# A vision tower's memory layer on one core: three dense and five gathered heads instead of four and four, in 48 slots

## The chip, the cores and the metric

The kernel runs on one core of a Trainium2 chip. The metric is the device time of one launch, in microseconds, on that core; the number compared is the median over runs.

## The reference, cut to what matters

Each of 64 images is handled alone: 4x4 patches are pooled and attended to (256 tokens of 64 channels), a two-way selective scan follows, and then a layer that looks its keys and values up in a large table. The last is what the change is about:

```python
q = (x @ Wq_pk).reshape(b, n, 2, 8, 32)          # two halves, 8 heads
sim = einsum('pbnhd,pkhd->pbnhk', q, pk_keys)    # 64 keys a half
scores, idx = top_k(sim, 16)                     # 16 of 64, both halves
score = scores[0][..., :, None] + scores[1][..., None, :]
index = idx[0][..., :, None] + 64 * idx[1][..., None, :]
final_scores, pk = top_k(score, 16)              # 16 of 256 pairs
w = softmax(final_scores)
k, v = weighted sums of 16 rows of keys_table / values_table
# then causal attention over the 256 tokens with these k and v, 8 heads, and Wo
```

So every token and head picks 16 of 4096 table rows (128 numbers each, key and value) and their weights; a head's keys and values are weighted sums of these rows.

## The kernel before, in words

**Two ways to form a head's keys and values.** Heads 0 to 3 are *dense*: the whole table of the head (4096 rows) is multiplied by a weight matrix that is zero but for the chosen rows. Heads 4 to 7 are *gathered*: GpSimd fetches the chosen rows by indirect DMA, and TensorE sums them with their weights. A *unit* is one head and one half (128) of the tokens; DU = 8 dense units, GU = 8 gathered ones.

**Slots.** An image takes one period of 64 slots (SLOTS, L39), 16 for each dense head. In slot s TensorE (period, L931) issues the first product half of slot s-2 (product_part, L841), the exponents of s-1 (exponents, L866: two matmuls of 512 columns, the second after ScalarE's relu), the second product half, a part of the gathered sums (gather_sums, L876), the overs of s (overs, L856: one matmul of 512 columns, with what is to be masked), one step of attention and the slot's pieces. ScalarE does a relu (over_limit, L1110) and an exponential (weights, L1115) in each slot. Attention has eight turns an image, one a head, of eight slots each (order in WINDOW, L47); three turns are carried over into the next image's period (CARRIED, L48). VectorE's negmax of a turn waits for TensorE's scores.

**Pieces.** FIRST (L68), SECOND (L131) and OWN (L185) are written by hand: a row is a slot, `v.T3` is piece T3 on VectorE, p is TensorE and a ScalarE. FIRST runs two images ahead (patches, scan), SECOND one ahead (scores, top 16, lists), OWN in the image's own period. Every engine goes through its pieces in this order and waits at semaphores. The names that matter: kv0 to kv11 patch projections; dc0 to dc7 decays on ScalarE; B, sf/sb and C the scan on VectorE (operands of 1024 columns); S0 to S7 the sums of the scan on TensorE; y, g, bk the gate and output of the scan; T0 to T19 the first top 16; G and L the second top 16 of gathered and dense units; R0 to R7 turn the positions found for a unit into table rows (two operations of 800 columns, L1527 and L1530); tr0 and tr1 turn lists and weights onto partitions; wb0 and wb1 spread the weights (spread_weights, L1608); A0, A1, hi, re, mi, lo split the dense scores into three bf16 parts; e0 to e7 write one-hot counts (VectorE L1600 and L1605, TensorE L837, 16 matmuls).

**Lists.** A group is four units, two heads, 64 lists of 128 rows (HALF; GROUPS = 2). When R3 or R7 is done, VectorE writes the group's rows twice beside each other (L1536), TensorE transposes rows and weights through bank big_b (L805, L806), VectorE casts the rows to integers (L1543) and ScalarE copies the weights (L1087). tr0 stands in slot 58 of the period before, tr1 in slot 11 of the image's own.

**Gathers.** gather_image (L619) on GpSimd:

```python
for u in range(PARTS):                                    # 16 parts
    if u % 8 == 0:
        pool.wait_ge(rows_ready, b * GROUPS + (u // 8 + 1))
    wait(pool, summed, b * PARTS + (u - RING + 1))        # ring of 4 parts
    for j in range(PART):                                 # 8 gathers of 128 rows
        pool.indirect_dma_start(out=gath[:, u % RING, j, :], ...)
```

That is 128 gathers an image. A gathered list is summed by a matmul with 8 columns (L885), two instructions each, two lists a slot, into the second half of dense_ps. The number of images, heads and tokens fixes the rest.

**SyncE's queue** (L584) goes through even slots: tile loads (load_tile, L546: 256 KB of the table and 192 KB of split scores each, four slots ahead of their use), at slot 2 and 58 the stores of split scores, at 12 the load of a coming image (2 MB), at 24 the output, at 28 the scan's states (stored, then broadcast to all partitions, 4 x 512 KB), at 38 to 46 four more of these.

## Time and profile before

| | us |
|---|---|
| median of 3 runs | 15221.16 |
| lowest and highest run | 15214.16, 15280.85 |
| the profiled execution's own time | 15298.9 |
| its span, first to last instruction | 15296.7 |
| busy in the span: TensorE, VectorE | 13707.7, 10056.9 |
| busy in the span: ScalarE, GpSimd | 8425.0, 9137.4 |

The profile records one execution. A busy time is the union of an engine's instructions; the ends of matmuls are modelled. "Waited for" names what released an engine after an idle stretch. "Issue" is time in which nothing that the profile shows was waited for. The granted clock is TensorE's share of its full speed.

### The profile page before, as it was taken

To read this page: it belongs to the slowest core of one execution; us is meant where nothing else is said; L and a number is where in the kernel's file an instruction comes from. 1 tells how busy PE (TensorE), PEld (TensorE's weight loads), DVE (VectorE), ACT (ScalarE), POOL (GpSimd) and SP (SyncE) were. 2 spreads that over 40 slices of the span, in tenths; PEclk is the share of its full clock that TensorE was granted. 3 is DMA by queue.
4 is the path that set the end of the run, shared out by engine and by line. 5 is a ranking of instruction groups with operands and counts; after the bars stand their busy time and mean duration, and the time that the engine had idled before them with its cause. 6 is when DMAs were issued, how large, how long until landed. Compare 5 with 4: busy or idle time off the path is not lost.

```text
span 15296.7 us, 269394 instructions
## 1 busy us (share of the span) xinstructions
PE 13707.7 (90%) x75331; PEld 10221.7 (67%) x76604; DVE 10056.9 (66%) x36782; ACT 8425.0 (55%) x18054; POOL 9137.4 (60%) x8196
## 2 busy tenths in 40 slices
PE   4989999999999999999989989999899998999999
PEld 3666666666666666666666666666666666666666
DVE  6666666666666666666666666666666666666663
ACT  2555555555555555555555555555555555555555
POOL 1666566665665666556665665666555656566656
PEclk7999899999998999998999998999899899999999
DMA  2555554545554545445454454454544545455544
GB/s 78 133 135 130 130 135 126 138 127 132 134 131 127 132 128 136 125 129 132 125 139 125 134 138 123 129 138 127 132 124 131 134 122 139 125 133 135 128 126 123
DMA packets 1555960, 1975.92 MB, mean 129 GB/s; under 512 B 264638, under 2 KB 1054270, under 8 KB 1546046
## 3 DMA queue, kind: packets, MB, share of 16 engines
q1 hardware_dynamic: 1292094, 1418.19, 35.0%
q0 software_dynamic: 262144, 537.40, 14.0%
q8 instruction: 760, 12.45, 0.4%
q14 instruction: 962, 7.88, 0.2%
HBM read 1881.20 MB, written 73.40 MB: 128 GB/s over the span
## 4 chain that ended last, share of the span: by engine, by line
PE 72%; DMA 10%; DVE 7%; issue 4%; ACT 4%; SPq 2%; ACTq 0%; DVEq 0%
PE bank L849 22%; DMA moving<-keyspace 9%; PE bank L885 7%; PE bank L752 7%; PE bank L863 5%; PE bank L871 5%; PE bank L874 4%; PE bank L837 3%; PE bank L699 3%; PE bank L915 2%; DVE decay L1403 2%; PE bank L900 2%; PE bank L907 2%; PE bank L792 2%; ACT over L1113 2%
## 5 line engine op out<-in xcount | busy, mean ns | idle before, releaser
L628 POOL DMA_INDIRECT gath<-in_table_dram,rowsT x8192 | 9137.2, 1115 | 6108.8 <-issue 2387.4
L849 PE MATMUL bank<-weight,rowtab 128*128 128x256 f32 x16384 | 5446.0, 416 | 480.1 <-ACT weight L1119 230.6
L1119 ACT ACTIVATE weight<-bank 128x512 f32<-128x512 f32 x4096 | 2437.3, 595 | 3030.3 <-PE bank L874 1983.5
L849 PEld LDWEIGHTS bank<-weight,rowtab 128*128 128x128 f32 x16384 | 3057.4, 204 | 1466.4 <-issue 881.8
L1113 ACT ACTIVATE over<-bank,seventeen 128x512 bf16<-128x512 f32 x4096 | 2812.8, 687 | 1967.7 <-PE bank L863 1932.7
L885 PEld LDWEIGHTS bank<-spread,gath 128*128 128x128 f32 x16384 | 2652.9, 204 | 271.8
L885 PE MATMUL bank<-spread,gath 128*128 128x8 f32 x16384 | 2206.2, 243 | 0.0
L863 PE MATMUL bank<-moving,pick_b 96*128 96x512 bf16 x4096 | 1627.4, 397 | 435.9 <-DMA moving<-keyspace 435.1
L1621 DVE TENSOR_REDUCE negmax<-bank 128x1 f32<-128x128 f32 x512 | 148.8, 291 | 2339.3 <-PE bank L916 2339.3
L871 PE MATMUL bank<-moving,pick_b 96*128 96x512 bf16 x4096 | 1667.3, 407 | 0.0
L752 PE MATMUL bank<-decay,ident 128*128 128x256 f32 x4096 | 1099.2, 416 | 184.0 <-DVE decay L1413 183.9
L874 PE MATMUL bank<-over,block_b 128*128 128x512 bf16 x2823 | 1160.7, 411 | 63.2
L1403 DVE TENSOR_TENSOR_SCAN decay<-decay,wide 128x1024 f32<-128x1024 f32 x512 | 1160.7, 2282 | 13.5
L863 PEld LDWEIGHTS bank<-moving,pick_b 96*128 96x128 bf16 x4096 | 769.3, 188 | 442.7 <-issue 442.7
L752 PEld LDWEIGHTS bank<-decay,ident 128*128 128x128 f32 x4096 | 813.9, 208 | 334.5 <-issue 227.0
L874 PEld LDWEIGHTS bank<-over,block_b 128*128 128x128 bf16 x4096 | 424.5, 104 | 843.0 <-ACT over L1113 379.5
L1631 DVE SCALAR_TENSOR_TENSOR acc<-bank,rrow,acc 128x64 f32<-128x64 f32 x1024 | 242.0, 278 | 1096.3 <-issue 645.3
L1045 ACT ACTIVATE decay<-delta,a_neg 128x255 f32<-128x255 f32 x2048 | 866.0, 501 | 4.3 <-DVE mx L1388 4.3
L1600 DVE TENSOR_TENSOR onehot<-keys_b,idx_b 128x2048 bf16<-128x2048 bf16 x512 | 622.7, 1216 | 3.0 <-PE bank L837 2.9
L699 PEld LDWEIGHTS bank<-wkv,pix 128*128 128x128 f32 x4096 | 511.8, 192 | 140.6 <-issue 128.5
L1413 DVE TENSOR_TENSOR decay<-decay,wide 128x1024 f32<-128x1024 f32 x512 | 602.1, 1218 | 0.0
L699 PE MATMUL bank<-wkv,pix 128*128 128x130 f32 x4096 | 580.0, 285 | 6.0 <-ACT pix L1010 5.5
(250 smaller groups left out, 18667.0 us busy)
## 6 DMA issues: line engine op xcount, KB each, us to landing
rowtab<-in_tableD_dram SPq DMA_DIRECT2D x2048, 256.0 KB
wide<-states SPq DMA_DIRECT2D x512, 512.0 KB, 4.3
moving<-keyspace SPq DMA_DIRECT2D x2048, 128.0 KB
pix<-in_x_dram SPq DMA_DIRECT2D x128, 1024.0 KB
moving<-keyspace SPq DMA_DIRECT2D x2048, 64.0 KB
gath<-in_table_dram,rowsT POOLq DMA_INDIRECT x8192
keyspace<-split SPq DMA_DIRECT2D x256, 256.0 KB, 2.3
out_dram<-acc SPq DMA_DIRECT2D x64, 64.0 KB, 1.8
```

The lines of the kernel that those rows point to most:

```text
L628: pool.indirect_dma_start(out=gath[:, u % RING, j, :], out_offset=None, in_=table, in_offset=bass.IndirectOffsetOnAxis(ap=rowsT[k][:, g:g ...
L699: last = mm((big_a, scan_ps)[c % 2][:, (n - n0) * KVW:(n - n0 + 1) * KVW], pix[:, n * TOK + t * P:n * TOK + (t + 1) * P], wkv[:], start=Tr ...
L752: mm(scan_ps[:, r * TOK:(r + 1) * TOK], ident[:], decay[r][:, n * TOK:(n + 1) * TOK], start=(n == 0 and r == 0), stop=False, skip_group_ch ...
L849: last = mm(dense_ps[:, 0:TOK], rowtab[n % RING][:, s % 2 * 2 + half, :], weight[s % 2][:, half * TOK:(half + 1) * TOK], start=(s % 16 == ...
L863: mm(d_ps[:], pick_b[:, 1, :], moving[n % RING][:, s % 2 * 2:s % 2 * 2 + 2, :].rearrange("p j l -> p (j l)"), start=True, stop=True).then_ ...
L871: mm(z_ps[:], pick_b[:, 0, :], moving[n % RING][:, s % 2 * 2:s % 2 * 2 + 2, :].rearrange("p j l -> p (j l)"), start=True, stop=False)
L874: mm(z_ps[:], block_b[:], over[:], start=False, stop=True).then_inc(z_ready, 1)
L885: last = mm(dense_ps[:, col:col + 8], gath[:, u % RING, i, :], spread[u // 8][:, u % 8 * PART + i, :], start=False, stop=True, skip_group_ ...
L1045: last = af(decay[r][:, n * TOK + 1 - r:(n + 1) * TOK - r], delta[:, 1 - r:TOK - r], ACT.Exp, scale=a_neg[:, r * STATE + n:r * STATE + n + 1])
L1113: af(over[:], d_ps[:], ACT.Relu, scale=-1.0, bias=seventeen[:, 0:1]).then_inc(over_ready, 1)
L1119: af(weight[s % 2][:], z_ps[:], ACT.Exp).then_inc(weight_ready, 1)
L1403: ins = v.tensor_tensor_scan(d, d, j, 0.0, ALU.mult, ALU.add)
```

## The change

DENSE is 3: heads 0 to 2 are dense, 3 to 7 gathered. A period has 48 slots, an image 160 gathers in 20 parts of eight. A group is one head, two units, 32 lists; its sums stand in eight slots from SUMS[g] on, four lists a slot, in a bank of their own (sums_ps, the former big_a, whose other users move to scan_ps and misc), and ScalarE copies them out with a wait of its own (keep_gathered). Instead of tr0 and tr1, VectorE transposes 32x32 blocks from SBUF to SBUF: the rows of a group after its second R (written as integers by L1536's successor), and the weights of all five groups at once in wh. The constant own is changed to the order of partitions that this gives. R0 to R9 and wb0 to wb4 replace R0 to R7 and wb0, wb1. Attention turns take six slots, two are carried over. The dense scores are split in three sets (heads 0 and 1 of either half, head 2 with both halves); e0 to e5 replace e0 to e7, and ten onehot instructions replace twelve. SyncE stores set 0 and 1 at slot 34, set 2 at slot 12 of the image's own period, and sends the output at 14. Increments of the semaphore `held` on TensorE are dropped in most places. The schedules are written anew; the last part of FIRST, and SECOND from slot 20 on with OWN, are shown.

```diff
-DENSE = 4
+DENSE = 3
 DU = DENSE * TILES
 GU = UNITS - DU
-GROUPS = 2
-HALF = 64
-SLOTS = 64
+GH = PK_HEADS - DENSE
+SPAN = 32
+SLOTS = 16 * DENSE
 PART = 8
-PARTS = 2 * HALF * GROUPS // 2 // PART
+PARTS = GH * SPAN // PART
 RING = 4
-GLAG = 2
 BIG = 256.0
 
 
-WINDOW = (3, 6, 7, 0, 1, 4, 5, 2)
-CARRIED = 3
+SUMS = (2, 12, 21, 31, 40)
+
+
+WINDOW = (2, 7, 3, 0, 4, 5, 1, 6)
+WSLOTS = 6
+CARRIED = 2
...
+29 a.dc0
+30 a.dc1
+31 a.dc2 v.B0
+32 a.dc3 v.sf0
+33 a.dc4 v.sb0
+34 a.dc5 v.B1 v.sf1
+35 a.dc6 v.sb1
+36 a.dc7 v.B2 v.sf2
+37 v.sb2
+38 v.B3 v.sf3
+39 v.sb3
+40 v.C0
+41 p.S0 v.C1
+42 p.S1 p.S2 v.C2
+43 p.S3 v.C3
+44 p.S4 p.S5
+45 p.S6 p.S7
+46 p.y v.y
+47 p.g a.g v.g p.bk v.h2
...
+20 v.T19 v.cp a.cp v.pr0
+21 v.i v.L0 v.L1 v.L2
+22 v.L3 v.wd a.wd
+23 v.pr1 v.wx a.ln
+24 v.sel v.G0 v.A0
+25 p.A0 a.hi0
+26 v.G1 v.A1 v.re0 a.mi0
+27 v.e0 v.lo0 p.A1 a.hi1
+28 v.G2 v.re1 a.mi1
+29 v.e1 v.lo1 p.e0 a.e0
+30 v.G3 v.e2 p.e1 a.e1
+31 v.G4 p.e2 a.e2
+32 v.e3 v.wg a.wg
+33 p.e3 a.e3
+35 v.R0
+36 v.R1
+37 v.wh
+41 v.wb0 v.wb1 v.A2
+43 v.R2
+44 v.R3 v.wb2 v.R4
+45 v.R5
+46 v.R6
+47 v.R7 v.wb3
 """
 
 OWN = """
-2 v.R4
-4 v.R5
-7 v.R6
-9 v.R7
-11 p.tr1 a.tr1 v.tr1
-13 v.wb1
+2 v.wb4 v.R8
+3 v.R9
+6 v.e4
+7 p.A2 a.hi2
+8 v.re2 a.mi2
+9 v.lo2 v.e5 p.e4 a.e4
+10 p.e5 a.e5
 """
+
+
+LOAD_X, STORE_OUT, STORE_2, STORE_0, STORE_1, STORE_BC = 12, 14, 12, 34, 34, 28
+LOAD_C = (36, 38, 40, 42)
...
-        own[p, p % 64 // 16 * 2 + p // 64] = 1.0
+        own[p, p % 32 // 16 * 4 + p // 32] = 1.0
...
-        z_ps, d_ps, dense_ps, att_ps, big_a, big_b, scan_ps, misc = bank
+        z_ps, d_ps, dense_ps, att_ps, sums_ps, big_b, scan_ps, misc = bank
...
-                    if u % 8 == 0:
-                        pool.wait_ge(rows_ready, b * GROUPS + (u // 8 + 1))
+                    if u % 4 == 0:
+                        pool.wait_ge(rows_ready, b * GH + (u // 4 + 1))
...
-                if name[:2] == "tr":
-                    g = int(name[2])
-                    pe.wait_ge(rowx_ready, a * GROUPS + g + 1)
-                    pe.wait_ge(wtx_ready, a + 1)
-                    if g == 0:
...
-            def gather_sums(b, u, q):
-
+            def gather_sums(b, g, q):
+
+                u = 4 * g + q // 2
+                if q % 2 == 0:
+                    pe.wait_ge(gathered[u % RING], b * (PARTS // RING * PART * 16) + (u // RING + 1) * PART * 16)
                 if q == 0:
-                    pe.wait_ge(gathered[u % RING], b * (PARTS // RING * PART * 16) + (u // RING + 1) * PART * 16)
-                    if u % 8 == 0:
-                        pe.wait_ge(spread_ready, b * GROUPS + u // 8 + 1)
-                    pe.sem_inc(held, 1)
-                for i in (2 * q, 2 * q + 1):
-                    col = TOK + u % 4 * 64 + i * 8
-                    last = mm(dense_ps[:, col:col + 8], gath[:, u % RING, i, :],
-                              spread[u // 8][:, u % 8 * PART + i, :], start=False, stop=True, skip_group_check=True)
-                if q == 3:
+                    pe.wait_ge(spread_ready, b * GH + g + 1)
+                    wait(pe, kept_g, b * GH + g)
+                for i in range(4 * q, 4 * q + 4):
+                    last = mm(sums_ps[:, i * 8:i * 8 + 8], gath[:, u % RING, i % PART, :],
+                              spread[g][:, i, :], start=True, stop=True)
+                if q % 2 == 1:
                     last.then_inc(summed, 1)
...
-                    flat = wexp[:, DU:, :].rearrange("p (g u) j -> p g (u j)", g=GROUPS)
-                    v.tensor_copy(wtx[:], flat.unsqueeze(2).to_broadcast([P, GROUPS, 2, HALF])).then_inc(wtx_ready, 1)
+                    wait(dve, spread_ready, a * GH)
+                    mark["wT"] = step(v.transpose(wT[:], wexp[:, DU:, :].rearrange("p u j -> p (u j)")))
                 if name[0] == "R":
...
-                    if u % 4 == 3:
-                        g = u // 4
+                    if u % 2 == 1:
+                        g = u // 2
                         after(mark["R"])
-                        part = row_f[:, g * 4:g * 4 + 4, :].rearrange("p u j -> p (u j)")
-                        off = headoff[:, g * HALF:(g + 1) * HALF]
-                        v.scalar_tensor_tensor(rowx[:, g], part.unsqueeze(1).to_broadcast([P, 2, HALF]), 1.0 / FRAC,
-                                               off.unsqueeze(1).to_broadcast([P, 2, HALF]),
-                                               ALU.mult, ALU.add).then_inc(rowx_ready, 1)
-                if name[:2] == "tr":
-                    g = int(name[2])
-                    dve.wait_ge(wT_ready, a * GROUPS + g + 1)
-                    for y in range(2):
-                        last = v.tensor_copy(rowsT[ka][y * 64:(y + 1) * 64, g * HALF:(g + 1) * HALF],
-                                             big_b[y * 64:(y + 1) * 64, y * HALF:(y + 1) * HALF])
-                    last.then_inc(rows_ready, 1)
+                        part = row_f[:, 2 * g:2 * g + 2, :].rearrange("p u j -> p (u j)")
+                        mine = slice(g * SPAN, (g + 1) * SPAN)
+                        after(step(v.scalar_tensor_tensor(rowx[:, mine], part, 1.0 / FRAC, headoff[:, mine],
+                                                          ALU.mult, ALU.add)))
+                        v.transpose(rowsT[ka][:, mine], rowx[:, mine]).then_inc(rows_ready, 1)
...
-                dve.wait_ge(wT_ready, a * GROUPS + g + 1)
-                wait(dve, summed, (a + (-1)) * PARTS + 8 * (g + 1))
-                src = wT[:, g * HALF:(g + 1) * HALF].unsqueeze(2).to_broadcast([P, HALF, 8])
-                v.tensor_tensor(spread[g][:], src, own[:].unsqueeze(1).to_broadcast([P, HALF, 8]),
+                if "wT" in mark:
+                    after(mark["wT"])
+                wait(dve, summed, (a + (-1)) * PARTS + 4 * (g + 1))
+                src = wT[:, g * SPAN:(g + 1) * SPAN].unsqueeze(2).to_broadcast([P, SPAN, 8])
+                v.tensor_tensor(spread[g][:], src, own[:].unsqueeze(1).to_broadcast([P, SPAN, 8]),
                                 ALU.mult).then_inc(spread_ready, 1)
```

## Rows read from the trace of the kernel before

**Rows 1.** The page: busy time by engine, and the chain that ended last

```profile
PE 13707.7 (90%) x75331; PEld 10221.7 (67%) x76604; DVE 10056.9 (66%) x36782; ACT 8425.0 (55%) x18054; POOL 9137.4 (60%) x8196
...
PE 72%; DMA 10%; DVE 7%; issue 4%; ACT 4%; SPq 2%; ACTq 0%; DVEq 0%
```

**Rows 2.** The timeline of GpSimd and of VectorE: start, duration, line, operation

```profile
8237.77 2.02 POOL L628 DMA_INDIRECT gath<-in_table_dram,rowsT  x1 [0.30 <-issue]
...
8257.74 0.94 POOL L628 DMA_INDIRECT gath<-in_table_dram,rowsT  x1 [0.30 <-issue]
8258.99 0.94 POOL L628 DMA_INDIRECT gath<-in_table_dram,rowsT  x1 [0.30 <-issue]
...
8236.75 2.29 DVE L1403 TENSOR_TENSOR_SCAN decay<-decay,wide 128x1024 f32<-128x1024 f32 x1
```

**Rows 3.** The gathers' line: count, least, median and longest ns, waits

```profile
L628 POOL DMA_INDIRECT gath<-in_table_dram,rowsT x8192: 938/944/3028, 305.5 to 15245.6; - x200
...
  DVE rowsT L1543: 2137.6, 64
  PE bank L885: 1583.9, 493
```

**Rows 4.** The timeline of TensorE over a little more than one slot

```profile
8104.38 0.38 PE L871 MATMUL bank<-moving,pick_b 96*128 96x512 bf16 x1
...
8105.24 0.51 PE L885 MATMUL bank<-spread,gath 128*128 128x8 f32 x4
8105.61 0.38 PE L863 MATMUL bank<-moving,pick_b 96*128 96x512 bf16 x1
8105.82 1.50 PE L699 MATMUL bank<-wkv,pix 128*128 128x130 f32 x12
8107.16 0.60 PE L849 MATMUL bank<-weight,rowtab 128*128 128x256 f32 x2
8107.59 0.38 PE L871 MATMUL bank<-moving,pick_b 96*128 96x512 bf16 x1
```

**Rows 5.** The chain in order of time: start, duration, what

```profile
8256.47 0.59 PE bank L819 x4
...
8279.64 1.00 PE bank L837 x16
```

**Rows 6.** Windows: busy time of each engine, granted clock, transfer share, GB/s

```profile
15083.00:15246.50 163.50, 157.55 (x911) 115.31 (x927) 24.50 (x59) 97.05 (x196) 123.71 (x128) 1.00 0.53 145
8058.70:8297.40 238.70, 216.74 (x1177) 160.83 (x1197) 156.93 (x574) 131.59 (x282) 142.69 (x128) 0.91 0.49 129
...
8133.30:8163.10 29.80, 24.40 (x83) 16.33 (x82) 15.93 (x54) 9.88 (x22) 12.57 (x12) 0.60 0.48 114
```

**Rows 7.** Who waited for whom, TensorE: us in total, times, longest

```profile
PE bank L863 <- DMA moving<-keyspace: 435.1, 123, 6.7
```

**Rows 8.** Groups of VectorE in one image, 8058.7 to 8297.4: busy us, mean ns

```profile
L1600 DVE TENSOR_TENSOR onehot<-keys_b,idx_b 128x2048 bf16<-128x2048 bf16 x8 | 9.7, 1214 | 0.0
...
L1527 DVE TENSOR_TENSOR apart<-pair_row,fin_p 128x800 f32<-128x800 f32 x8 | 7.9, 986 | 0.2
...
L1613 DVE TENSOR_TENSOR spread<-wT,own 128x512 f32<-128x512 f32 x2 | 1.4, 680 | 0.0
...
L1536 DVE SCALAR_TENSOR_TENSOR rowx<-row_f,headoff 128x128 f32<-128x128 f32 x2 | 0.6, 292 | 0.1
```

**Rows 9.** Gathers in 8214-8268, 8067-8105, 8003-8030, 8058.7-8297.4 and 15083-15247

```profile
L628 POOL DMA_INDIRECT gath<-in_table_dram,rowsT x32 | 45.4, 1418 | 12.5 <-issue 9.4 <-PE bank L885 3.0
...
L628 POOL DMA_INDIRECT gath<-in_table_dram,rowsT x31 | 30.3, 977 | 9.4 <-issue 9.1 <-PE bank L885 0.3
...
L628 POOL DMA_INDIRECT gath<-in_table_dram,rowsT x19 | 23.4, 1233 | 5.8 <-issue 5.8
...
L628 POOL DMA_INDIRECT gath<-in_table_dram,rowsT x128 | 142.7, 1115 | 96.1 <-issue 36.0 <-PE bank L885 31.6 <-DVE rowsT L1543 28.5
...
L628 POOL DMA_INDIRECT gath<-in_table_dram,rowsT x128 | 123.7, 967 | 55.4 <-issue 37.5 <-DVE rowsT L1543 16.6 <-PE bank L885 1.2
```

More of the change, by code:

```diff
@@ L395, in build @@
         weight = [sb(f"weight{k}", [P, 2 * TOK]) for k in range(2)]
[L396 to L397 removed]
+        kvd = sb("kvd", [P, TOK])
+        kvg = sb("kvg", [P, TOK])
         qT = sb("qT", [C, TOK])
@@ L940, in period @@
                         product_part(b + (-1 if late else 0), (s - 2) % SLOTS, 1)
[L941 to L944 removed]
+                    for g in range(GH):
+                        if main and SUMS[g] <= s < SUMS[g] + 8:
+                            gather_sums(b, g, s - SUMS[g])
                     if main:
                         overs(b, s)
[L947 removed]
+                    w, stage = turn_of(s)
                     if carried if w < CARRIED else main:
[L949 removed]
+                        attention(b, k, w, stage)
                     for lead, name in pieces("p", s, fst, snd, main):
@@ L1162, in period @@
                         keep(b + (-1 if s < 16 else 0), s // 16 - 1 if s >= 16 else DENSE - 1)
+                    for g in range(GH):
+                        if s == (SUMS[g] + 8) % SLOTS and (carried if s < SUMS[g] else main):
+                            keep_gathered(b + (-1 if s < SUMS[g] else 0), g)
                     if main:
                         over_limit(b, s)
-                    w = s // 8
+                    w, stage = turn_of(s)
                     if carried if w < CARRIED else main:
-                        attention(b, k, w, s % 8)
+                        attention(b, k, w, stage)
                     for lead, name in pieces("a", s, fst, snd, main):
```

412 lines of the change are left out of this document (164 added, 248 removed).

## The prediction

> **What bounds the kernel now.** I read the page first. TensorE is busy for 90% of the span and leads the closing chain with 72%; VectorE stands at 66%, GpSimd at 60%, ScalarE at 55% [rows 1]. That invites one to count only what the change takes from TensorE. The second view, the timeline of the gathers, gives their own rate: a quiet gather takes 0.94 us and the next begins 0.30 us later, one every 1.25 us (8257.74, 8258.99 [rows 2]). In the third, the gathers' line, GpSimd in 64 images lost 2137.6 us to row lists and 1583.9 us to sums that had not yet freed the ring [rows 3]: 33.4 + 24.7 = 58.1 us an image in which others held it up. The first gather starts at 305.5, the last at 15245.6 [rows 3], so an image takes (15246.5 - 305.5)/64 = 233.5 us, TensorE sets that pace, and 305.5 us lie ahead of it and 50 behind.
>
> **TensorE's side of the change.** At full clock one slot runs from z at 8104.38 to z at 8107.59, less the 1.34 us of kv matmuls from 8105.82 to 8107.16: 1.87 us, of which four gather matmuls (two lists) take 0.37 us [rows 4]. So the dense part is 1.50 us, one gathered list 0.185 us. Sixteen slots go: -24.0 us. A onehot piece of sixteen matmuls is 1.00 us [rows 5] and two of eight go: -2.0. Two transposes of the A pieces (four are 0.59 us [rows 5]) and the four of tr0 and tr1 go: -0.9. Thirty-two more lists: +5.9. Sum -21.0 us at full clock, -23 at the mean granted clock of 0.91 [rows 6]. The other end for a slot: in the last image, where nothing but slots, sums and attention is left, 64 slots took 163.5 us at full clock [rows 6], 2.55 us each; less 0.37 for sums and 0.44 for attention (eight turns of an estimated 3.5 us) it is 1.74, the surplus being waits for ScalarE: -28 instead of -24. TensorE alone would then need 233.5 - 23 = 210 us an image, between 205 and 215. Its two transfer stalls stay (435.1 us in 123 times [rows 7], 6.8 us an image): the image load and the state broadcast keep their places in SyncE's queue between tile loads. The dropped semaphore increments on TensorE I cost at nothing; the matmuls in flight hide them.
>
> The new order puts steps that had a slot between them into one: g, its exponential, VectorE's g and bk all stand in slot 47, S1 and S2 in 42, xz, ez and uz0 in 25. In 47 I expect TensorE to wait for about 2 us (two small ScalarE instructions, VectorE behind R7). That is inside TensorE's 210; bounds 0 and 6 us, and it is covered as long as GpSimd paces.
>
> **VectorE, ScalarE and SyncE.** VectorE is busy for 156.93 of 238.70 us in the image looked at [rows 6]. Two more units of R are 2 x (0.986 + 0.986) = +3.9 [rows 8], two units that change from a four-pass to a five-pass search an estimated +0.5, the onehot instructions of 2048 columns fall from 12 to 10 (-2.4, at the 1.2 us of [rows 8]), the spreads are smaller but five (+0.6, from 0.68 for 512 columns), casts and the copy of wtx go (-1.2). The six transposes show nowhere in the trace. Their nearest row is the 128x128 result at 292 ns [rows 8], 1.8 us in all; the upper end is 0.986 each, 6 us; I take the nearer. The Trainium skill, "VectorE: DVE Perf Modes", The three transpose paths, measures 311 ns for a 128x128 bf16 transpose in 32x32 blocks; by that six would be some 1.9 us, which no row here shows. About 160 us, covered by 70 us of idle time. ScalarE loses a relu and an exponential in each of sixteen slots and four small copies, and is covered. On SyncE the third head's store comes at slot 12, just ahead of the image load, and waits for a count copied two slots before; behind it queue the tile loads, which have four slots in hand. The two other stores at 34 wait for e3 of slot 33, which may delay one tile load by a slot; the same four slots cover it.
>
> **GpSimd's side.** It goes from 128 to 160 gathers: 160 x 1.248 = 199.7 us if nothing disturbs it. But a gather beside a scan of 2.29 us takes 2.02 us [rows 2]; the stretch with the scans has a mean of 1418 ns over 32 gathers, a quiet one 977 [rows 9]. Over the image the mean is 1115, a surcharge of (1115 - 944) x 128 = 21.9 us. Three terms come on top, because GpSimd will no longer stand idle beside such work. The 28.5 us in which it waits for the list [rows 9] hold R and onehot work; where the same kind of work ran, in 8003 to 8030, the mean was 1233, so 28.5/1.53 gathers x 0.29 = 5.4 us. The 24.7 us of ring waits at the average surcharge of 0.17: 3.0. Two more R units 0.8, two onehot instructions fewer about as much back. Together 30 us, bounds 22 (nothing more collides) and 38 (all the added time as dense as the scans' stretch). So GpSimd's pace is 229.7 us. The lists are in time for it: R1 stands in slot 36, and the ring lets group 0 of the next image start only from slot 42 on, when group 4's first part is summed. Groups follow each other by 9 or 10 slots, the ring holds one whole group, and a part may be fetched from two to some five and a half slots after its predecessor's: about 3.5 slots or 17 us of play, against a transfer stall with its slow clock of some 15 us. I therefore add only 2 us of idle time: **231.7 us an image**.
>
> **The sum.** GpSimd's 229.7 is above TensorE's 210: the bound changes engine, and of TensorE's 23 us all but 2 are lost. Sixty-three images x 231.7 = 14597; the last one without VectorE's work 160 x (0.967 + 0.30) = 203 [rows 9], where it now took 163.5; filling the ring ahead of the first image 20. Ahead of it 290 us (the first list is two R units and the tr step earlier; bounds 265 and 305), behind it 45 (50 now). Sum 15155 us, 142 below the span of 15296.7. The profiled execution took 15298.9 us and the median is 15221.16, 78 less, so I put the difference on the median: 15080 us, -0.9%. A measurement can tell about 0.5% from no change.
>
> **The rivals.** *Forecast, GpSimd paces at 227 to 234 us (0.52):* mostly faster by over 0.5%, a small part (0.06) within.
> *Coupled (0.17), no change:* GpSimd and TensorE each wait for the other through the four-part ring, 5 us idle an image instead of 2. For it: 17 us of play against a stall of 15 is tight. Against: the stalls lie where gathers are quick. +3 x 63 = 189: 15270, within 0.5%.
> *TensorE's clock (0.19), slower:* in the 29.8 us behind the image load TensorE had 24.40 us of busy time and a granted clock of 0.60 [rows 6], that is, mostly 1.2 instead of 2.4 GHz. If the waits for gathers at the head of each group have this effect, TensorE's 210 x 0.91 = 191 us of full-clock time stretch. It decides from 191/231.7 = 0.82 of mean clock; at 0.80 an image takes 238.9: +7.2 x 63 = 454, 15530 us (+2.0%). For it: TensorE will be idle for 40 us an image instead of some 25. Against: these waits come in pieces of a us or so, twenty an image, and in the last image the clock was 1.00 though TensorE waited for ScalarE in most slots [rows 6].
> *Lists late (0.03), slower:* the change does not get its lists out early and the 28.5 us wait stays: 258 us an image, 16750.
> *Gathers undisturbed (0.09), faster:* the slow gathers are then a matter of what else ran there (the state broadcasts share the transfer engines), and no more of them come. GpSimd at 200 to 208, TensorE's 210 decides, with 2 us of coupling 212: -19.7 x 63 = -1240, 13840. Against it: the slow gather ends with the scan [rows 2]. The Trainium skill, "SBUF — State Buffer", Who interferes with whom, says that a VectorE instruction with two inputs in SBUF takes only the read side of the ports shared with GpSimd, and infers that generating descriptors needs the write side; by that rule scans would not slow gathers and this rival would win. The trace disagrees: 2.02 us beside a scan, 0.94 without.
>
> **The numbers.** Predicted 15080. Faster 0.46 + 0.09 = 0.55; same 0.06 + 0.17 = 0.23; slower 0.22. The range takes in the forecast with contention down to 25 us an image (-5 x 63 = -315, about 14780), the coupled case, and the clock case to 0.805; outside are the undisturbed gathers, late lists and the far half of the clock case: 14780 to 15480.
>
> **What would show it.** Right: GpSimd's waits for lists and sums fall from 58 us an image to a few; the mean gather is 1.11 to 1.15 us; the chain names GpSimd and its transfers; TensorE's share falls to about 80% with new waits at the sums; first to last gather about 14820 us. Wrong: GpSimd still idle by 10 us or more an image (another engine paces), a mean gather below 1.05, a mean clock under 0.82, or large waits at bk or S0.

## The result and the profile after

| | before | after |
|---|---|---|
| median, 10 runs each, us | 15244.62 | 14770.97 |
| lowest and highest run | 15214.16, 15337.18 | 14753.66, 14794.9 |
| span of the profiled execution | 15296.7 | 14833.2 |
| first gather, last gather | 305.5, 15245.6 | 269.4, 14797.5 |
| mean granted TensorE clock | 0.916 | 0.865 |

The ratio is 0.968 (0.9661 to 0.97): 3.2% faster, where 0.9% was forecast. The median lies 9 us below the low end of the range.

The page of the kernel after, busy time by engine and the chain that ended last:

```profile
PE 13078.4 (88%) x69954; PEld 9906.9 (67%) x71100; DVE 10191.2 (69%) x37886; ACT 7019.7 (47%) x15750; POOL 11352.7 (77%) x10244
...
POOL 38%; PE 35%; issue 13%; DVE 7%; DMA 4%; ACT 1%; SPq 0%; POOLq 0%; ACTq 0%; DVEq 0%
```

Before, TensorE led that chain with 72% and GpSimd did not stand in it [rows 1]. Now GpSimd leads, with the gathers' issue gaps beside it, though TensorE's busy share (88%) is still the higher one. The groups of GpSimd and of VectorE's scan (count, busy us, mean ns, idle us before them):

```profile
L619 POOL DMA_INDIRECT gath<-in_table_dram,rowsT x10240 | 11352.5, 1109 | 3445.5 <-issue 3074.9
...
L1364 DVE TENSOR_TENSOR_SCAN decay<-decay,wide 128x1024 f32<-128x1024 f32 x512 | 1168.5, 2283 | 19.9
```

Who waited for whom (us in total, times, longest), with GpSimd's waits and three of TensorE's:

```profile
POOL gath L619 <- issue: 3074.9, 10060, 1.9
...
PE bank L848 <- DMA gath<-in_table_dram,rowsT: 729.1, 241, 9.6
...
POOL gath L619 <- DVE rowsT L1498: 268.9, 1, 268.9
...
PE bank L755 <- DVE wout_g L1386: 111.9, 64, 2.0
...
PE bank L827 <- DMA moving<-keyspace: 70.0, 59, 2.8
```

GpSimd waits for the first list, 268.9 us at the start, and for no other in 64 images; in the kernel before, lists took 2137.6 us in 64 waits [rows 3]. The ring's waits are the last entry of GpSimd's own account of idle time; the same entry answers to "PE bank L885: 1583.9" of [rows 3]:

```profile
L619 POOL DMA_INDIRECT gath<-in_table_dram,rowsT x10240: 942/947/6214, 269.4 to 14797.5; - x197
...
  PE bank L848: 101.7, 179
```

The account of an image closes with these: 11352.5/64 = 177.4 us in gathers, 3074.9/64 = 48.0 us in the 0.30 us between them, 101.7/64 = 1.6 us for the ring. That is 227.0 us, and from the first gather's start to the last one's end, (14798.4 - 269.4)/64, it is 227.0 too. TensorE meanwhile waits 729.1/64 = 11.4 us an image for gathered rows.

Two stretches, one image and the last one (engines' busy us with counts, granted clock, transfer share, GB/s):

```profile
7790.40:8017.80 227.40, 195.33 (x1092) 148.90 (x1109) 158.97 (x591) 108.97 (x247) 178.92 (x160) 0.89 0.47 128
14596.90:14798.50 201.60, 175.29 (x859) 127.86 (x873) 27.58 (x66) 78.61 (x166) 153.08 (x160) 0.83 0.40 107
```

The last image shows that GpSimd paces it too: before, with 128 gathers in it, TensorE ran this stretch in 163.5 us [rows 6]; now 160 gathers of 957 ns with their gaps need 201.6, and forecast were 203.

What the gathers lose, they lose beside VectorE. The timeline of GpSimd and then that of VectorE, over the same 11 us:

```profile
7972.09 1.04 POOL L619 DMA_INDIRECT gath<-in_table_dram,rowsT  x1 [0.31 <-issue]
7973.43 2.03 POOL L619 DMA_INDIRECT gath<-in_table_dram,rowsT  x1 [0.30 <-issue]
7975.77 0.94 POOL L619 DMA_INDIRECT gath<-in_table_dram,rowsT  x1 [0.30 <-issue]
7977.02 1.92 POOL L619 DMA_INDIRECT gath<-in_table_dram,rowsT  x1 [0.31 <-issue]
...
7980.49 1.95 POOL L619 DMA_INDIRECT gath<-in_table_dram,rowsT  x1 [0.30 <-issue]
```

```profile
7972.41 2.29 DVE L1364 TENSOR_TENSOR_SCAN decay<-decay,wide 128x1024 f32<-128x1024 f32 x1
...
7975.93 2.25 DVE L1364 TENSOR_TENSOR_SCAN decay<-decay,wide 128x1024 f32<-128x1024 f32 x1
7978.09 1.20 DVE L1355 TENSOR_TENSOR wide<-wide,du 128x1024 f32<-128x1024 f32 x1
7979.39 2.29 DVE L1364 TENSOR_TENSOR_SCAN decay<-decay,wide 128x1024 f32<-128x1024 f32 x1
```

The three scans end at 7974.70, 7978.18 and 7981.68; the three long gathers end at 7975.46, 7978.94 and 7982.44, each 0.76 us later. A quiet gather lasts 0.94. So some 0.18 us after its start a gather comes to a point at which it stands still until the scan is over, and then needs the other 0.76. That reads as a wait for an instruction's end, not as a slower transfer.

The wait can last for more than one instruction. Once an image a gather takes 5.0 us; here first the gather, then VectorE beside it:

```profile
7939.31 5.04 POOL L619 DMA_INDIRECT gath<-in_table_dram,rowsT  x1 [0.30 <-issue]
```

```profile
7938.65 1.22 DVE L1355 TENSOR_TENSOR wide<-wide,du 128x1024 f32<-128x1024 f32 x1
7939.77 1.23 DVE L1564 TENSOR_TENSOR onehot<-keys_b,idx_b 128x2048 bf16<-128x2048 bf16 x1
...
7941.29 2.29 DVE L1364 TENSOR_TENSOR_SCAN decay<-decay,wide 128x1024 f32<-128x1024 f32 x1
```

It started beside the first of five instructions that follow each other without a gap (the two left out are short), and ended 0.77 us after the scan, the last of them. The trace holds 62 gathers of 5.0 to 5.1 us. Each is 4.1 us above a quiet one, so they make 4.0 us of what an image loses; the kernel before has none of that length. The gather at 7977.02 was let go although the next two-input instruction followed its scan at once. What decides between the two cases stays open.

### The profile page after: what moved, and what is told of

Same layout as the page of the kernel before. It is cut to its first block, busy times and chain, and to the rows that moved or that the text cites. A ratio compares the mean times of both kernels' runs of the same rounds, so it can differ in the third digit from the quotient of the medians.

```text
span 14833.2 us, 241202 instructions
## 1 busy us (share of the span) xinstructions
PE 13078.4 (88%) x69954; PEld 9906.9 (67%) x71100; DVE 10191.2 (69%) x37886; ACT 7019.7 (47%) x15750; POOL 11352.7 (77%) x10244
## 4 chain that ended last, share of the span: by engine, by line
POOL 38%; PE 35%; issue 13%; DVE 7%; DMA 4%; ACT 1%; SPq 0%; POOLq 0%; ACTq 0%; DVEq 0%
POOL gath L619 38%; PE bank L814 8%; PE bank L848 6%; PE bank L737 5%; PE bank L691 3%; DMA moving<-keyspace 2%; PE bank L774 2%; PE bank L827 2%; PE bank L834 2%; DMA gath<-in_table_dram,rowsT 1%; PE bank L837 1%; PE bank L879 1%; PE bank L872 1%; DVE best_i L1405 1%; PE bank L755 1%
## 5 line engine op out<-in xcount | busy, mean ns | idle before, releaser
L619 POOL DMA_INDIRECT gath<-in_table_dram,rowsT x10240 | 11352.5, 1109 | 3445.5 <-issue 3074.9
L814 PE MATMUL bank<-weight,rowtab 128*128 128x256 f32 x12288 | 4297.1, 435 | 281.9 <-issue 114.1
L848 PEld LDWEIGHTS bank<-spread,gath 128*128 128x128 f32 x20480 | 3036.3, 214 | 1007.9 <-DMA gath<-in_table_dram,rowsT 716.3
L1067 ACT ACTIVATE over<-bank,seventeen 128x512 bf16<-128x512 f32 x3072 | 2116.8, 689 | 3050.4 <-PE bank L827 3032.8
L848 PE MATMUL bank<-spread,gath 128*128 128x8 f32 x20480 | 2784.5, 263 | 729.4 <-DMA gath<-in_table_dram,rowsT 729.1
L1073 ACT ACTIVATE weight<-bank 128x512 f32<-128x512 f32 x3072 | 1828.8, 595 | 2940.0 <-remote 1515.3
L814 PEld LDWEIGHTS bank<-weight,rowtab 128*128 128x128 f32 x12288 | 2436.2, 216 | 970.1 <-issue 376.3
L827 PE MATMUL bank<-moving,pick_b 96*128 96x512 bf16 x3072 | 1268.7, 413 | 70.7 <-DMA moving<-keyspace 70.0
L834 PE MATMUL bank<-moving,pick_b 96*128 96x512 bf16 x3072 | 1309.0, 426 | 0.0
L1364 DVE TENSOR_TENSOR_SCAN decay<-decay,wide 128x1024 f32<-128x1024 f32 x512 | 1168.5, 2283 | 19.9
L1490 DVE TENSOR_REDUCE row_f<-apart 128x16 f32<-128x800 f32 x640 | 631.1, 986 | 22.1
L1487 DVE TENSOR_TENSOR apart<-pair_row,fin_p 128x800 f32<-128x800 f32 x640 | 627.3, 980 | 0.3
```

The lines of the kernel that those rows point to most:

```text
L619: pool.indirect_dma_start(out=gath[:, u % RING, j, :], out_offset=None, in_=table, in_offset=bass.IndirectOffsetOnAxis(ap=rowsT[k][:, g:g ...
L814: last = mm(dense_ps[:, 0:TOK], rowtab[n % RING][:, s % 2 * 2 + half, :], weight[s % 2][:, half * TOK:(half + 1) * TOK], start=(s % 16 == ...
L827: mm(d_ps[:], pick_b[:, 1, :], moving[n % RING][:, s % 2 * 2:s % 2 * 2 + 2, :].rearrange("p j l -> p (j l)"), start=True, stop=True).then_ ...
L834: mm(z_ps[:], pick_b[:, 0, :], moving[n % RING][:, s % 2 * 2:s % 2 * 2 + 2, :].rearrange("p j l -> p (j l)"), start=True, stop=False)
L848: last = mm(sums_ps[:, i * 8:i * 8 + 8], gath[:, u % RING, i % PART, :], spread[g][:, i, :], start=True, stop=True)
L1067: af(over[:], d_ps[:], ACT.Relu, scale=-1.0, bias=seventeen[:, 0:1]).then_inc(over_ready, 1)
```

## The experiments

Every run was compared with the kernel before on the same chip, whose median was 15212.95 to 15250.78 us from set to set. A first set asks which engine sets the pace.

**Fewer gathers, in both kernels.** Each part of eight fetches six lists, and the sums use the sixth in place of the last two; the counts that TensorE waits for go from 8 to 6 a part.

```diff
-                    for j in range(PART):
+                    for j in range(6):
...
-                    last = mm(sums_ps[:, i * 8:i * 8 + 8], gath[:, u % RING, i % PART, :],
+                    last = mm(sums_ps[:, i * 8:i * 8 + 8], gath[:, u % RING, min(i % PART, 5), :],
```

> The changed kernel with six of every eight gathers issued (120 an image instead of 160); the two lists left out are summed from an earlier list's rows, so TensorE, VectorE and ScalarE do the same work. Theory (GpSimd paces): its own pace falls to 120 x 1.25 + about 20 = 170 us an image, TensorE's 210 (205 to 215) takes over, and the time falls from about 14770 to 13660 (13350 to 13980), with TensorE's waits for gathers gone. Rival (TensorE, VectorE or the hand-over between them paces already): within 1% of 14770.

> The kernel before with six of every eight gathers issued (96 an image instead of 128), the sums again with the same work. Theory (TensorE paces before the change): no change within 0.7% of the kernel before, GpSimd's waits grow from 58 to about 100 us an image. Rival (GpSimd's gathers already cost time before): faster by 2% or more.

The changed kernel took 13439.41 us (0.8804, 0.8767 to 0.8842), the kernel before 15207.83 (0.9977, 0.9951 to 1.0003). The waits of GpSimd and TensorE in the changed kernel with six of eight, then of the kernel before with six of eight:

```profile
POOL gath L619 <- issue: 2206.2, 7103, 12.0
POOL gath L619 <- PE bank L848: 2188.4, 576, 12.2
```

```profile
POOL gath L628 <- PE bank L885: 3978.0, 692, 13.9
POOL gath L628 <- DVE rowsT L1543: 2563.8, 64, 308.0
```

A quarter of the gathers is worth nothing before and 9% after: the bound has changed engine. In the first GpSimd now waits 34.2 us an image for TensorE's sums, and first to last gather, 271.7 to 13401.7, gives 205.2 us an image. That is TensorE's own pace with these gathers, forecast at 210 between 205 and 215.

**More work on TensorE, in both kernels.** The first exponent matmul of a slot is issued twice; the second overwrites the first with the same numbers. 

```diff
+                mm(z_ps[:], pick_b[:, 0, :], moving[n % RING][:, s % 2 * 2:s % 2 * 2 + 2, :].rearrange("p j l -> p (j l)"),
+                   start=True, stop=True)
                 mm(z_ps[:], pick_b[:, 0, :], moving[n % RING][:, s % 2 * 2:s % 2 * 2 + 2, :].rearrange("p j l -> p (j l)"),
```

> The changed kernel with the first exponent matmul of each slot (512 columns bf16, 0.216 us at full clock) issued twice, the same result: 10.4 us more of TensorE's work an image. Theory (GpSimd paces with some 20 us of play in TensorE): 14780 within 0.7%, the waits for gathers shrink by about that work. Rival (TensorE is still at the bound beside GpSimd): +10 us an image, 15430.

> The kernel before with the same doubling: 13.8 us more of TensorE's work an image at full clock. Theory (TensorE paces before the change): slower by 14 to 15 us an image, +6% (4 to 7%). Rival (the ScalarE round trip or the transfers set the pace of a slot, and a matmul more is hidden): below 2%.

The changed kernel took 14791.76 us (0.973, 0.970 to 0.976): 12 to 21 us above the two medians without it (14779.47, 14770.97), and by the ratios to the kernel before (0.9705 and 0.968) 0.3 to 0.5% above. That is at most some 1.2 us an image for 10.4 us of work, so TensorE had nearly all of it to spare. The kernel before took 15445.2 (1.0155, 1.0138 to 1.0172), 232 us or 3.6 us an image more, far less than the work put in: busy time by mean clock, 14084.2 x 0.950 against 13707.7 x 0.916, is 12.9 us an image more. The reason stands in the view of the cores, here of the changed and of the old kernel with the doubled matmul:

```profile
core 0: 14786.3 us, clock 0.897
```

```profile
core 0: 15423.4 us, clock 0.950
```

Without it they had 0.867 and 0.916. The added matmuls filled waits, and the clock granted rose, which paid for most of them. Dividing TensorE's work by a fixed clock, as the expectation did, was wrong. The time also stayed below the 2% that the expectation gave to its rival. TensorE's idle time in the span fell from 1589 us (15296.7 - 13707.7) to 1339 (15423.4 - 14084.2), so a part of the added work went into gaps in which TensorE waited for others, as the rival has it. That GpSimd did not set the pace before is shown by the six of eight gathers, not by this run.

**Is it the second input?** A second set asks what makes a gather slow. In sixteen of the first top-16 steps of an image VectorE gets one more instruction over 768 columns, once with two inputs in SBUF and once with one.

```diff
+                    if int(name[1:]) < 16:
...
+                        mark["x"] = step(v.tensor_tensor(extra[:], ident[:].unsqueeze(1).to_broadcast([P, 6, P]), ident[:].unsqueeze(1).to_broadcast([P, 6, P]), ALU.mult))
```

```diff
+                    if int(name[1:]) < 16:
...
+                        mark["x"] = step(v.tensor_reduce(extra[:, :, 0], ident[:].unsqueeze(1).to_broadcast([P, 6, P]), AX, ALU.max))
```

> The changed kernel with one more VectorE instruction in each of T0 to T15: a product of two inputs in SBUF, 768 columns, some 0.95 us, 16 an image; nothing reads it. Theory (GpSimd paces and two-input VectorE work holds up its gathers): each costs about 0.45 us, +7 us an image, 15230 (14990 to 15440), mean gather up from 1109 to about 1150 ns. Rival (gathers are not disturbed by such work, or GpSimd does not pace): no change within 0.5%.

> As the run before it, with a maximum over one input of the same 768 columns instead of the product. Theory (only a second input in SBUF disturbs a gather): no change within 0.5% of 14770, mean gather 1109 ns as before. Rival (VectorE's 16 us of additional work an image is what costs): the same rise as in the run with two inputs.

The groups of the gathers and of the added instruction, two inputs first:

```profile
L620 POOL DMA_INDIRECT gath<-in_table_dram,rowsT x10240 | 11579.0, 1131 | 3443.8 <-issue 3031.8
...
L1433 DVE TENSOR_TENSOR extra<-ident 128x768 bf16<-128x768 f32 x1024 | 967.3, 945 | 0.0
```

```profile
L620 POOL DMA_INDIRECT gath<-in_table_dram,rowsT x10240 | 11321.7, 1106 | 3485.5 <-issue 3069.6
...
L1433 DVE TENSOR_REDUCE extra<-ident 128x6 bf16<-128x768 f32 x1024 | 968.5, 946 | 0.0
```

Instructions of one length, in one place: with two inputs the mean gather is 1131 ns and the time 15039.22 us (0.9852, 0.9811 to 0.9894), with one it is 1106 and 14871.66 (0.9751, 0.9706 to 0.9796). The gathers alone with no addition had 1103 to 1109. So one input costs the gathers nothing. The two instructions also differ in what they write (768 columns and 6), so this pair alone does not single out the second input; the runs below, which leave the outputs as they are, do. The one-input instruction's 15 us an image of VectorE's time still cost some 92 us in all against the plain kernel run again (below), half of them as longer waits for the ring: 3485.5 - 3069.6 - 279.8 = 136 us in place of 90.5. With two inputs the rise was smaller than forecast (1131 ns for about 1150, some 260 us for 460). With one input the time lay 0.7% above 14770, outside the 0.5% of the expectation.

**The same, by taking it away.** The changed kernel was run again, then with the second input of R0 to R7 in PSUM, then with three more such moves: `du` of B, the queries in the first product of the patch attention (q0), and the scores in its product with the values (pv0). The arithmetic is the same.

```diff
+                    if u == 0:
+                        dve.wait_ge(count_copied, a * 6 + 4)
+                        after(step(v.tensor_copy(big_b[:, 0:GU * TOPK], fin_p[:].rearrange("p u j -> p (u j)"))))
+                    places = big_b[:, 0:GU * TOPK].rearrange("p (u j) -> p u j", j=TOPK) if u < 8 else fin_p
...
-                                               fin_p[:, u, :].unsqueeze(2).to_broadcast([P, TOPK, PAIRS]),
+                                               places[:, u, :].unsqueeze(2).to_broadcast([P, TOPK, PAIRS]),
```

```diff
-        du = sb("du", [INNER, TOK])
+        du = misc[:, 0:TOK]
...
-                                                      qs[:, :, 0:C].unsqueeze(2).to_broadcast([P, TILES, N, C]),
+                                                      misc[:, 256:400].rearrange("p (t c) -> p t c", t=TILES)[:, :, 0:C]
+                                                      .unsqueeze(2).to_broadcast([P, TILES, N, C]),
...
+                    sc3p = misc[:, 0:TOK].rearrange("p (m h) -> p m h", h=HEADS)
+                    after(step(v.tensor_tensor(sc3p, sc3, rs3, ALU.mult)))
...
-                        sc3.unsqueeze(3).to_broadcast([P, nt, HEADS, D]), ALU.mult))
+                        sc3p.unsqueeze(3).to_broadcast([P, nt, HEADS, D]), ALU.mult))
```

> The changed kernel unaltered, as the standard for the three runs beside it and against the two runs with additional VectorE work. Both theories: 14770 within 0.5%.

> The changed kernel with the second input of R0 to R7 read from PSUM (VectorE first copies the 160 positions into a bank that TensorE leaves alone from slot 34 to slot 2), so that these eight differences have one input in SBUF; the same result. Theory (GpSimd paces, and a two-input VectorE instruction holds up its gathers): the surcharge of eight of ten R units, about 2.5 us an image, goes: 14610 (14530 to 14700). Rival (the surcharge has another cause): no change within 0.3%, or a little slower by the copy.

> As the run before it, and also the second input of B0 to B3, of the product in q0 and of the product in pv0 in PSUM; the same result. Theory: another 4 us of surcharge an image goes (two products of 2048 columns 2.7, four B instructions 1 to 2), 14360 (14200 to 14500), the mean gather falls from 1109 to about 1070 ns, and GpSimd still paces at about 220 us an image. Rival: as for the run before it, or slower because inputs in PSUM take VectorE longer and TensorE waits for it.

| | median us | ratio | mean gather, ns |
|---|---|---|---|
| changed kernel again | 14779.47 | 0.9705 (0.9683 to 0.9727) | 1103 |
| R in PSUM | 14673.41 | 0.9621 (0.9605 to 0.9637) | 1090 |
| four moves | 14454.45 | 0.9477 (0.9461 to 0.9493) | 1066 |

The gathers of the last of them:

```profile
L619 POOL DMA_INDIRECT gath<-in_table_dram,rowsT x10240 | 10920.6, 1066 | 3440.0 <-issue 3044.9 <-DVE rowsT L1505 269.6 <-PE bank L848 125.5
```

Nothing was added to or taken from GpSimd, and VectorE does as much as before, even a copy more. Its 375.5 us less in gathers (11296.1 in the kernel run again) is 325 us in the time. This is the strongest evidence for the step that the prediction stood on: GpSimd paces, and what paces GpSimd in part is VectorE's second input from SBUF.

The traces say it instruction by instruction. Take the gathers whose point of standing still (some 0.17 us after their start) falls well inside a VectorE instruction, and call one held if it then takes over 0.1 us more than a quiet one. With four moves R products with both inputs in SBUF held 98 of 99 such gathers, and those with one in PSUM none of 273. Scans in the changed kernel held 98% of 446, the added instruction of one input none of 723, that of two inputs 82% of 487. There is one exception. The in-place onehot product (L1568, `onehot<-onehot,count_b`, 128x2048 bf16) also reads both inputs from SBUF, and held none of 38 in the changed kernel. Why is open.

**Without scans.** In the changed kernel each scan is replaced by two maxima over one input of 1024 columns, so the recurrence is left out.

```diff
-                    ins = v.tensor_tensor_scan(d, d, j, 0.0, ALU.mult, ALU.add)
...
+                    after(step(v.tensor_reduce(extra[:, 0:4], d.rearrange("p (n l) -> p n l", l=TOK), AX, ALU.max)))
+                    ins = v.tensor_reduce(extra[:, 4:8], j.rearrange("p (n l) -> p n l", l=TOK), AX, ALU.max)
```

> The changed kernel with each scan instruction replaced by two maxima over one input of 1024 columns each (the recurrence of the scan is left out; VectorE's time is about the same). Theory: the scans are the greatest part of the surcharge, some 11 to 13 us of 26 an image; GpSimd's pace falls to about 215 us: 14000 (13850 to 14250), mean gather about 1030 ns. Rival (the gathers beside the scans are slow for other reasons, such as the state broadcasts): no change within 1%.

It took 14227.41 us (0.9342, 0.9314 to 0.9371) with a mean gather of 1046; forecast were 14000 and 1030. The scans' share of the surcharge is (1103 - 1046) x 160 = 9 us an image, about a third of it (25.4 in the run again), and not the nearly half that I had put on them.

**Scans in four pieces.** If a gather waits until the VectorE instruction that it meets is over, shorter instructions cost it less, though they are no less work. On top of the four moves, each scan of 1024 columns is issued as four of 256; each row holds four sequences, and the state starts again at zero.

```diff
-                    ins = v.tensor_tensor_scan(d, d, j, 0.0, ALU.mult, ALU.add)
+                    for n in range(4):
+                        part = slice(n * TOK, (n + 1) * TOK)
+                        ins = v.tensor_tensor_scan(d[:, part], d[:, part], j[:, part], 0.0, ALU.mult, ALU.add)
```

> The kernel with four kinds of operands in PSUM (14454), and each scan of 1024 columns issued as four of 256, one a state; the decays at the seams are zero, so the result is the same. If a gather is let in between two short instructions, its wait is shorter: surcharge down by 4 to 6 us an image, 14150 (14000 to 14300). If instructions that follow each other leave it no gap, or it waits once per instruction: no gain, and VectorE's 24 additional instructions cost up to 2 us an image: 14450 to 14600.

It took **14058.9 us** (0.9231, 0.9212 to 0.9249), the best version here: 7.7% below the kernel before and 4.8% below the changed one. The groups of gathers and scans, then the timeline of GpSimd, then that of VectorE:

```profile
L619 POOL DMA_INDIRECT gath<-in_table_dram,rowsT x10240 | 10481.6, 1024 | 3573.2 <-issue 3052.3 <-DVE rowsT L1509 268.9 <-PE bank L848 252.0
...
L1369 DVE TENSOR_TENSOR_SCAN decay<-decay,wide 128x256 f32<-128x256 f32 x2048 | 1250.5, 673 | 19.9
```

```profile
7985.68 1.39 POOL L619 DMA_INDIRECT gath<-in_table_dram,rowsT  x1 [0.30 <-issue]
7987.37 0.94 POOL L619 DMA_INDIRECT gath<-in_table_dram,rowsT  x1 [0.30 <-issue]
7988.62 1.37 POOL L619 DMA_INDIRECT gath<-in_table_dram,rowsT  x1 [0.31 <-issue]
7990.29 0.95 POOL L619 DMA_INDIRECT gath<-in_table_dram,rowsT  x1 [0.30 <-issue]
```

```profile
7983.86 2.45 DVE L1369 TENSOR_TENSOR_SCAN decay<-decay,wide 128x256 f32<-128x256 f32 x4
...
7986.63 0.99 DVE L1498 TENSOR_TENSOR apart<-pair_row,bank 128x800 f32<-128x800 f32 x1
...
7988.55 2.46 DVE L1369 TENSOR_TENSOR_SCAN decay<-decay,wide 128x256 f32<-128x256 f32 x4
```

Four pieces together last 2.45 us instead of 2.29, but the gather that meets them takes 1.37 to 1.39 instead of 1.92 to 2.03. The one that starts at 7985.68 ends at 7987.07, 0.76 us after the fourth piece (7986.31). The one at 7990.29 met pieces as well and lost nothing, so it seems that one can also slip in between two. The gather at 7987.37 runs beside an R product of 0.99 us whose second input is now in PSUM, and takes 0.94.

**More in pieces.** Then the C products and the onehot instructions too, in four each.

```diff
-                        last = v.tensor_tensor(hs, hs, quarter[q], ALU.mult)
+                        for n in range(4):
+                            part = slice(n * TOK, (n + 1) * TOK)
+                            last = v.tensor_tensor(hs[:, part], hs[:, part], quarter[q][:, part], ALU.mult)
```

> The kernel with split scans (14059), and also C0 to C3 (eight products of 1024 columns) and the ten onehot instructions (2048 columns) issued as four each, the same result. If every two-input instruction holds a gather up for what is left of it, the surcharge falls by another 3 us an image; GpSimd would pace at about 212 and TensorE's own 206 is near: 13900 (13800 to 14000). Rival (only scans hold gathers up so long, and VectorE's 54 additional instructions cost 3 to 4 us an image on the way to TensorE): 14060 to 14250.

It took 14386.28 us (0.9441, 0.9414 to 0.9468): worse than without these pieces, and above both the forecast (13800 to 14000) and the rival (14060 to 14250). Gathers and products, then who waited for whom:

```profile
L619 POOL DMA_INDIRECT gath<-in_table_dram,rowsT x10240 | 10371.8, 1013 | 3993.2 <-issue 3070.1 <-PE bank L848 651.2 <-DVE rowsT L1511 271.9
...
L1383 DVE TENSOR_TENSOR decay<-decay,wide 128x256 f32<-128x256 f32 x2048 | 707.2, 415 | 0.0
```

```profile
POOL gath L619 <- PE bank L848: 651.2, 352, 8.9
...
PE bank L737 <- DVE decay L1383: 272.7, 62, 31.9
PE bank L803 <- DVE onehot L1586: 188.3, 125, 3.3
```

The gathers did get faster (1013), but GpSimd now waits 10 us an image for sums that TensorE has not done, against 4 with only the scans cut. A product of 1.22 us became four of 0.42, and TensorE waits for these pieces (272.7 and 188.3 us; 196.1 and 136.7 before them). In GpSimd's own account the gathers took 110 us less, the gaps between them 18 more and the waits for sums 399 more. That makes 307 of the 315 us between the two profiled executions. On TensorE the two rows above grew by 77 + 52 us. Its busy time rose as well, from 12664.8 to 12889.1 for the same 69954 instructions, with a mean clock of 0.875 in place of 0.892. How much of the slower clock follows from the new waits, and how much comes first, stays open.

## Why the prediction was right and where it missed

The direction, the engine that would become the bound and the loss of most of what TensorE saves (28.3 us an image by the run with six of eight, of which 6.4 are left) came as forecast; the size did not. Step by step:

- **TensorE's own time, forecast 210 us an image (205 to 215):** 205.2, with six of eight lists. At the good end of the bounds, but not by the steps alone: the mean clock was 0.932 where 0.91 was used, and 205.2 x 0.932 is the same 191 us of full-clock time that the prediction had. bk in slot 47 waits 111.9/64 = 1.7 us where 2 were forecast. Of its transfer stalls, which I had taken to stay, 70.0 us are left of 435.1 [rows 7], and 2.3 us in the run with six of eight. So 6.8 us an image stood in the 210 that did not come, and other time took their place, of which these runs show only a part (the wait for C products rose from 184.0 to 241.1 us). Since GpSimd paces, this changed nothing in the end.
- **Waits for lists and sums, forecast to fall from 58 us an image to a few:** 1.6 us, after the first list. The allowance of 2 us was good, the coupled rival is out, and lists are never late.
- **The six transposes, forecast 1.8 us:** five of 211 ns and one of 346 make 1.4, nearer to the small row than to the large one.
- **The gather's price beside VectorE:** this is the step that failed, in its size. Forecast were 30 us of surcharge an image (22 to 38), measured (1109 - 944) x 160 = 26.4. The surcharge already there was 21.9; the terms put on top for gathers that now run in the former waits, 5.4 for the list wait and 3.0 for the ring, came to 4.5 in all. The larger is the term of 5.4 us. I took its price, 0.29 us a gather, from the stretch 8003 to 8030, nineteen gathers of one image, as "the same kind of work". VectorE's groups in that stretch of the kernel before, by form:

```profile
L1413 DVE TENSOR_TENSOR decay<-decay,wide 128x1024 f32<-128x1024 f32 x8 | 9.4, 1218 | 0.0
...
L1605 DVE TENSOR_TENSOR onehot<-onehot,count_b 128x2048 bf16<-128x2048 bf16 x1 | 1.2, 1227 | 0.0
L1600 DVE TENSOR_TENSOR onehot<-keys_b,idx_b 128x2048 bf16<-128x2048 bf16 x1 | 1.2, 1216 | 0.0
```

  It held eight C products of the scan, 9.4 of 27 us, and no R at all. The wait itself, 8030.2 to 8058.7, held this:

```profile
L1600 DVE TENSOR_TENSOR onehot<-keys_b,idx_b 128x2048 bf16<-128x2048 bf16 x4 | 4.9, 1215 | 0.0
L1527 DVE TENSOR_TENSOR apart<-pair_row,fin_p 128x800 f32<-128x800 f32 x4 | 4.0, 990 | 0.2
...
L1605 DVE TENSOR_TENSOR onehot<-onehot,count_b 128x2048 bf16<-128x2048 bf16 x2 | 2.4, 1224 | 0.1
L1413 DVE TENSOR_TENSOR decay<-decay,wide 128x1024 f32<-128x1024 f32 x1 | 1.2, 1220 | 0.0
```

  The kinds differ, though both stretches hold about 15 us of two-input work. In the changed kernel a stretch with R instructions and no onehots, 8010 to 8056, has a mean gather of 1021, an excess of 0.08 and not 0.29:

```profile
L619 POOL DMA_INDIRECT gath<-in_table_dram,rowsT x35 | 35.7, 1021 | 10.7 <-issue 10.4 <-PE bank L848 0.3
```

  By that the term would be 28.5/1.33 x 0.08 = 1.7 us, but the stretch lacks the onehots of the wait. Counted over the whole trace of the changed kernel, with all that a gather takes above 944 ns put down to the instructions beside which it stood still, the gathers lose 0.30 us beside an R unit, an estimated 0.4 to 0.6 beside a onehot comparison and 0.35 to 0.4 beside a C product. (The run with R in PSUM bears the first out: 13 ns x 160 over eight units is 0.26.) With these the wait's four R, four comparisons and one C product make 3 to 4 us in place of 5.4. How the rest of the miss divides no run separates. Scans cost the gathers some 10.5 us an image, where it was 7.9, as the 5.0 us gathers end at a scan; B products cost 0.6, where it was 2.0. The lesson is one of reading: a price from nineteen gathers of one stretch was used without VectorE's rows beside it, and one from another single stretch would have missed to the other side.
- **First gather, forecast 290 (265 to 305):** 269.4. **Behind the last one, 45:** 34.8. **Last image, 203:** 201.6. **Ring filling, 20 us:** the first image took 242.8 us, 15 more than a full one.
- **The sum:** from first to last gather 14528 us, forecast about 14820. Over 64 images that is 227.0 us instead of 231.6 (a full image was forecast at 231.7, the last one shorter). The 4.6 us are 3.6 of surcharge, some 0.6 because a quiet gather with its gap is 1.244 us and not 1.248, and 0.4 of waits. They make 291 us over 64, and with 21 at the start and 10 at the end the 322 us between 15155 and 14833. The forecast gain was a small difference (142 us) of two large numbers, so 2% of the pace tripled it.
- **The low end of the range** holds a slip. Contention at 25 us gives 15080 - 315 = 14765, and "about 14780" was written. With 14765 the measured 14771 would have lain 6 us inside. The bound of the term itself was 22, not 25, and neither the start nor the tail was put at its end; those are 31 us more. The high end does not come out either: 191/0.805 is 237.3 us an image, and gives some 15430 and not 15480.
- **The clock rival:** it would have decided below 0.82 of mean clock. Measured were 0.865, and with TensorE's work made denser the time moved by 0.5% at most. With waits for gathers of 11.4 us an image the clock fell from 0.916, but not that far. In the last image it was 0.83, where it had been 1.00 [rows 6].
- **The rival of undisturbed gathers:** out: by the instruction of two inputs against that of one, by the moves to PSUM, and by the scans left out or cut. The Trainium skill, "SBUF — State Buffer", Who interferes with whom, says that a two-input VectorE instruction takes the shared read side and so contends with what reads SBUF on GpSimd, while generating descriptors would need the write side. The first half agrees with these runs, but for the onehot product named above (two inputs 1131 ns, one 1106, second input in PSUM 1066 against 1103); the inference on descriptors does not hold for these gathers. They also read their list of rows from SBUF, and whether it is that read which waits was not tried.
- **What would show it right:** a mean gather of 1.11 to 1.15 us: 1109 ns. TensorE's share of about 80%: 88%, since at a clock of 0.865 the same matmuls are busy for longer; the share of an engine that has lost the bound says little.

## What to carry to other kernels

When work moves to a second engine, compute that engine's own pace by count times its undisturbed duration plus gaps, then price the disturbance by the kind of VectorE instruction that will stand there, from gathers of many images and not from one stretch. Look at the longest gathers too: a back-to-back run of instructions can hold one for all its length. If GpSimd's indirect DMAs set the pace, look at VectorE's two-input instructions: put one input in PSUM where it is there anyway, and cut the longest ones up. Measure each cut: where TensorE waits for their end, as for the C products and the onehots here, more pieces lost time. A gain that is a small difference of two sums needs all of its terms at their ends in the range, not one of them.

## What the runs showed of the hardware that was not expected

- **A gather waits for the end of an instruction, or of several.** It stands still from some 0.18 us after its start until the scan beside it is over, then takes another 0.76 us, in three cases out of three above. Over the whole trace of the changed kernel the slow gathers that met one instruction end 0.73 to 0.77 or 0.81 to 0.83 us after it. Once an image one is held through a run of five instructions, for 5.0 us. The Trainium skill, "SBUF — State Buffer", Who interferes with whom, calls the port pair that VectorE shares with GpSimd an exclusive lock, and has the side that comes second fully blocked for the other's whole instruction in VectorE's two-port modes. The timelines look the same here beside scans with two inputs in SBUF. Cutting a scan of 2.28 us into four of 0.67 us took 42 ns off the mean of all gathers (1066 to 1024), though VectorE's scans then took 1250.5 us instead of 1168.5.
- **Not every two-input instruction holds a gather.** The in-place onehot product over 2048 bf16 columns held none of 38, the onehot comparison of the same size 86% of 263.
- **Denser matmul work raised the granted clock.** An estimated 12.9 us of full-clock matmuls more an image cost the kernel before 3.6 us, with its mean clock at 0.950 in place of 0.916; in the changed one some 10.4 us more cost at most 0.5%, and the clock rose from 0.867 to 0.897.
